# A fused decoder layer: small normalisations moved from VectorE to GpSimd, and the start, the row loads and the last sets reordered

**Profiler page.** One profiled execution on the slowest core, in us unless ns is written; L12 is line 12 of the kernel. 1 busy time (PEld: TensorE's weight loads), 2 busy tenths in 40 slices (PEclk: granted clock), 3 DMA queues, 4 the chain that ended last, 5 costly groups with the idle time before them and its releaser, 6 DMA issues.

```text
span 424.3 us, 10753 instructions
## 1 busy us (share of the span) xinstructions
PE 373.2 (88%) x3081; PEld 337.5 (80%) x3081; DVE 300.3 (71%) x1016; ACT 320.4 (76%) x1104; POOL 300.1 (71%) x382
## 2 busy tenths in 40 slices
PE   2789999999999999999998999957899899879740
PEld 1578998988989889889797897946889899869630
DVE  4766879889888878998687878766253343358846
ACT  5398789788788798888888888867787677867702
POOL 6886767767776787579989789765447678877710
PEclk9899999999999999999999999999999999999965
DMA  7999600000000000000100000016456775687421
GB/s 229 297 414 358 192 2 15 0 15 15 2 12 15 1 15 2 15 14 15 32 18 26 20 15 31 12 39 174 136 158 167 209 209 155 190 272 217 119 93 37
DMA packets 34013, 41.94 MB, mean 99 GB/s; under 512 B 4386, under 2 KB 22852, under 8 KB 33956
## 3 DMA queue, kind: packets, MB, share of 16 engines
q1 hardware_dynamic: 31264, 35.92, 28.2%
q0 software_dynamic: 2496, 5.25, 3.4%
q10 hardware_dynamic: 196, 0.08, 0.1%
HBM read 25.89 MB, written 15.34 MB: 97 GB/s over the span
## 4 chain that ended last, share of the span: by engine, by line
PE 55%; DVE 12%; POOL 11%; issue 8%; ACT 7%; DMA 4%; SPq 2%; ACTq 1%; DVEq 0%; POOLq 0%
PE ps L1279 8%; PE ps L1343 6%; PE ps L1355 6%; PE ps L1299 5%; PE ps L1444 5%; PE ps L1287 5%; PE ps L1254 4%; PE ps L1233 3%; PE ps L1235 3%; PE ps L1234 3%; ACT probs L555 3%; POOL x_slots L709 2%; POOL probs L724 2%; DMA x_in<-x_slots 2%; POOL rot L720 2%
## 5 line engine op out<-in xcount | busy, mean ns | idle before, releaser
L555 ACT ACTIVATE probs<-ps,negmax 128x128 f32<-128x128 f32 x256 | 90.8, 370 | 14.5 <-DVE negmax L843 13.6
L521 ACT ACTIVATE g_sb<-ps,vec_cols 128x128 f32<-128x128 f32 x184 | 57.4, 365 | 18.5 <-PE ps L1343 17.9
L1279 PE MATMUL ps<-kT,qT 128*128 128x128 f32 x512 | 68.5, 277 | 0.0
L724 POOL TENSOR_TENSOR probs<-probs,rden 128x512 f32<-128x512 f32 x64 | 66.7, 1043 | 2.3 <-DVE rden L848 2.2
L1279 PEld LDWEIGHTS ps<-kT,qT 128*128 128x128 f32 x512 | 63.6, 192 | 1.7
L739 POOL DMA_INDIRECT y_tokens<-y_out,y_to x46 | 45.9, 997 | 24.0 <-DVE y_out L991 18.9
L719 POOL TENSOR_TENSOR rot<-rope_cos,rope_sin 128x256 f32<-128x256 f32 x64 | 46.8, 731 | 18.6 <-DVE rope_sin L838 18.2
L562 ACT ACTIVATE probsT<-ps 128x512 f32<-128x512 f32 x64 | 38.7, 605 | 26.3 <-PE ps L1287 26.2
L1343 PE MATMUL ps<-xT,w_in 128*128 128x128 f32 x368 | 56.3, 276 | 1.2 <-ACT g_sb L521 1.2
L1355 PE MATMUL ps<-w_sb,g_sb 128*128 x368 | 56.1, 275 | 0.2 <-DVE y_out L991 0.2
L555 ACT ACTIVATION_READ_ACCUMULATOR probs<-ps,negmax 128x1 f32 x256 | 53.1, 208 | 0.0
(11 more groups left out here) (148 smaller groups left out, 863.2 us busy)
## 6 DMA issues: line engine op xcount, KB each, us to landing
w_in<-in_L_ffn_w_dram SPq DMA_DIRECT2D x46, 256.0 KB, 3.3
x_slots<-zeros SPq DMA_DIRECT2D x8, 680.0 KB, 8.6
x_slots<-zeros SPq DMA_DIRECT2D x8, 408.0 KB, 8.0
x_in<-x_slots SPq DMA_DIRECT2D x46, 68.0 KB, 3.0
y_pair<-y_tokens SPq DMA_DIRECT2D x8, 256.0 KB, 3.6
w_sb<-in_L_attn_w_qkv_dram SPq DMA_DIRECT2D x6, 256.0 KB, 4.7
ctx_in<-in_ctx_dram SPq DMA_DIRECT2D x16, 64.0 KB, 1.8
ctxT_in<-in_ctx_t_dram SPq DMA_DIRECT2D x16, 64.0 KB, 2.0
```

The costliest lines, as they stand in the source:

```text
L521: ins = act.activation(g_sb[:, u % 2, f, :], h_ps[which][:, j * SLOTS:(j + 1) * SLOTS], ACT.Gelu, bias=vec_cols[:, bass.ds(e * FT + (2 + f ...
L555: e = act.activation(probs[:, t, h, :], score_ps[t % 2][:, h * N:(h + 1) * N], ACT.Exp, bias=negmax[:, t, h:h + 1], accum_out=den[:, t, h: ...
L724: pool.tensor_tensor(probs[:, t, :, :], probs[:, t, :, :], rden[:, t, :].unsqueeze(2).to_broadcast([128, 4, N]), ALU.mult).then_inc(s_prob ...
L1279: ins = pe.matmul(score_ps[t % 2][:, j * N:(j + 1) * N], qT[:, r, side, pair, :], kT[:, r, pair, :], start=True, stop=True)
```

**Old kernel.**

| what | value |
|---|---|
| median of 3 runs | 427.54 us (424.19 to 428.96) |
| profiled execution | 426.16 us, span 424.3 us |
| PE busy | 373.2 us, 88% of the span |
| VectorE (DVE) busy | 300.3 us, 71% |
| ScalarE (ACT) busy | 320.4 us, 76% |
| GpSimd (POOL) busy | 300.1 us, 71% |
| chain that ended last | PE 55%, DVE 12%, POOL 11%, issue 8%, ACT 7%, DMA 4% |

**Reference program.**

```
x = layernorm(x + attn(x))          # attn has its own layer norm (gamma, beta), 16 heads of 64, rotary q and k
x = layernorm(x + cross(x, ctx))    # one head of 128, causal mask, keys = values = ctx
x = layernorm(x + moe(x))           # 8 experts, top 2, hidden 512, gelu, then an affine layer norm
# rotate(t) = concat([t1 * cos - t2 * sin, t2 * cos + t1 * sin])
```

**Patch.** Six things are altered together. (1) The three 128x128 normalisations of a turn (`xc`, `x1`, and `x2` in `x_all`) are done by GpSimd instead of VectorE. (2) The copies of the head outputs from PSUM, done by VectorE in turns below 8 and by ScalarE from 8 on, are done by VectorE in all turns. (3) A rotation is one GpSimd instruction over 512 columns, with the halves of `rope_sin` read in reverse order, instead of two over 256. (4) At the start `gamma`, `beta` and `b1` come already transposed from the host in one load, without a PE transpose and a VectorE copy; the memsets and the low parts of `w_qkv` are dealt out anew. (5) The `w1` loads of the first six tiles, and of the first tile of the second group, are issued before the wait for the scattered rows; ScalarE's first gelus are placed one slot later. (6) The fifth set of pairs is mixed after the last tile instead of between tiles 43 and 45, and the pairs of the last six sequences are loaded and waited for one sequence at a time, each in a PSUM bank of its own.

```
@@ GpSimd
-                pool.tensor_tensor(o[:, :, 0, :], co[:, :, 0, :], si[:, :, 1, :], ALU.add)
-                pool.tensor_tensor(o[:, :, 1, :], co[:, :, 1, :], si[:, :, 0, :], ALU.add).then_inc(s_rot, 1)
+                pool.tensor_tensor(o, co, si[:, :, ::-1, :], ALU.add).then_inc(s_rot, 1)
+
+            def normed(norm, n, dst, src):
+                pool.wait_ge(norm.s_rstd, n)
+                return pool.tensor_scalar(dst, src, norm.mv[:, 0, 0:1], norm.rstd[:, 0:1], ALU.subtract, ALU.mult)
...
                 if t.has(0):
                     normalise(b, 0)
+                if t.has(-3):
+                    normed(norm_2, b - 2, x_all[:, b - 3, 0:D], y2[:, :]).then_inc(s_x2, 1)
...
+                if b == -3:
+                    pool.memset(zeros[:, :], 0.0).then_inc(s_zeros, 1)
...
+                if t.has(-1):
+                    after(pool, s_turned, made(b + 2, B + 1))
+                    after(pool, s_y2, b - 2)
+                    normed(norm_1, b, x1[:, t.ring(-1), :], y1[:, :]).then_inc(s_x1, 1)
+                if t.has(3):
+                    after(pool, s_turned, b + 2)
+                    normed(norm_x, b + 4, xc[:, t.ring(3), :], x_all[:, b + 3, 0:D]).then_inc(s_xc, 1)
                 drain(b, 3)
...
+            k = FIRST_SETS - 1
+            norm_f.root(pool, k + 1, WIDE, k % Z_RING * WIDE)
+            norm_3.root(pool, k + 1, WIDE, k % Z_RING * WIDE)
@@ VectorE
-            dve.memset(zeros[:, :], 0.0).then_inc(s_zeros, 1)
-            dve.memset(ones[:, :], 1.0)
-            for buf in sums:
-                dve.memset(buf[:, 0:PAD, :], 0.0)
+            dve.memset(qT[0:HD, :, 1, :, :], 0.0).then_inc(s_blank, 1)
...
+                if b == -1:
+                    wqkv_low(3)
...
-                    normed(norm_2, b - 2, x_all[:, b - 3, 0:D], y2[:, :]).then_inc(s_x2, 1)
...
+                if b == -2:
+                    wqkv_low(1)
...
-                    normed(norm_x, b + 4, xc[:, t.ring(3), :], x_all[:, b + 3, 0:D]).then_inc(s_xc, 1)
-                if t.has(-1):
-                    normed(norm_1, b, x1[:, t.ring(-1), :], y1[:, :]).then_inc(s_x1, 1)
...
-                    dve.wait_ge(s_vecT, 1)
-                    dve.tensor_copy(vec_cols[:, :], probsT_ps[:, 0:2 + E * FT]).then_inc(s_vec, 1)
...
-                norm_f.moments(dve, mixed, at)
+                norm_f.moments(dve, mixed, at, None if k < FIRST_SETS else SETS[k][0] - GROUPS[1][0])
...
+            mix(FIRST_SETS - 1)
+            centre(FIRST_SETS - 1)
+            add_residual(FIRST_SETS - 1)
             last_norm(FIRST_SETS - 1)
@@ ScalarE
+            act.dma_start(vec_cols[:, :], vecs).then_inc(s_vec, 16)
+            act.dma_start(ident[:, :], masks[0]).then_inc(s_ident, 16)
...
+                if (b, slot) == (B, 1):
+                    begin_gelu()
@@ SyncE
             sp.wait_ge(s_tiles, 1)
+            for u in range(W_RING):
+                load_w1(u)
             for c in range(3):
                 sp.wait_ge(s_scattered[c], SCATTERED[c])
...
                     sp.wait_ge(s_tiles, 2)
+                    load_w1(u)
...
-            for k in range(FIRST_SETS, len(SETS)):
-                pair(k)
+            for n in range(GROUPS[1][0], B):
+                late_pair(n)
@@ TensorE
-            pe.wait_ge(s_first, 16 * 4)
-            pe.transpose(probsT_ps[:, 0:2 + E * FT], vec_rows[:, :], ident[0:2 + E * FT, 0:2 + E * FT]).then_inc(s_vecT, 1)
+            pe.wait_ge(s_ident, 16)
@@ constants
-VECTOR_LOWS, POOL_LOWS = [0, 2, 3], [1, 4, 5]
+VECTOR_LOWS, POOL_LOWS = [0, 1, 3, 4], [2, 5]
-ACT_HEADS = 8
+ACT_HEADS = B + 1
-PAIRS_AFTER = 33
-MIX_AT = {0: 31, 1: 34, 2: 37, 3: 40, 4: 43}
+PAIRS_AT = [33, 36, 39, 42, 44]
+MIX_AT = {0: 31, 1: 34, 2: 37, 3: 40}
```

More of the change, by code:

```diff
@@ L95, in after, with decoder_kernel @@
         eng.wait_ge(sem, count)
-def decoder_kernel(nc, x, ctx_kv, ln_gamma, ln_beta, w_qkv, w_out, b_out, gate_w, gate_b,
-                   w1, b1, w2, b2, ffn_g, ffn_b, rope, masks, route, ctx_t, out):
+def decoder_kernel(nc, x, ctx_kv, w_qkv, w_out, b_out, gate_w, gate_b,
+                   w1, w2, b2, ffn_g, ffn_b, rope, masks, route, ctx_t, vecs, out):
     with ExitStack() as stack:
@@ L124, in decoder_kernel @@
         xt_ps = ps[:, 4, 0:SLOTS]
-        mix_ps = [ps[:, 2, 0:WIDE * D], ps[:, 6, 0:WIDE * D], ps[:, 7, 0:WIDE * D]]
+        mix_ps = [ps[:, bank, 0:D] for bank in (2, 6, 7, 0, 1, 4)]
         ident = sb("ident", [128, 128])
@@ L141, in decoder_kernel @@
         ropes = sb("ropes", [128, 2, 2, HD])
-        vec_rows = sb("vec_rows", [2 + E * FT, 128])
         vec_cols = sb("vec_cols", [128, 2 + E * FT])
@@ L245, in __init__, with moments @@
                 self.tiles_done = 0
-            def moments(self, dve, tiles, at=0):
+            def moments(self, dve, tiles, at=0, made=None):
                 k = len(tiles)
@@ L251, in moments @@
                 for t, tile in enumerate(tiles):
+                    if made is not None:
+                        dve.wait_ge(s_mixed_pe, made + t + 1)
                     dve.bn_stats(self.stats[:, at + t, :], tile).then_inc(self.s_stats, 1)
@@ L281, in decoder_kernel @@
         s_x = [sem("x_first_loaded"), sem("x_rest_loaded")]
-        s_first = sem("ident_and_vectors_loaded")
+        s_ident = sem("ident_loaded")
         s_rope = sem("rope_tables_loaded")
@@ L301, in decoder_kernel @@
         s_cross = sem("cross_out_made")
-        s_vecT = sem("vec_transposed")
-        s_vec = sem("vec_cols_made")
+        s_vec = sem("vec_cols_loaded")
         s_half = sem("half_set")
@@ L363, in decoder_kernel @@
         s_y_out = [sem(f"tile_out_scattered_{n}") for n in range(Y_RING)]
-        s_paired = [sem(f"pairs_loaded_{k}") for k in range(len(SETS))]
+        s_paired = [sem(f"pairs_loaded_{k}") for k in range(FIRST_SETS)]
+        s_paired_late = [sem(f"late_pairs_loaded_{n}") for n in range(GROUPS[1][0], B)]
         s_gated = sem("first_expert_gated")
@@ L445, in load @@
                 row = sp.value_load(row_of[g][0:1, t:t + 1]).with_bounds(min_val=0, max_val=ROWS[g] - SLOTS)
-                e = sp.value_load(expert_of[g][0:1, t:t + 1]).with_bounds(min_val=0, max_val=E - 1)
                 after(sp, s_xt, u - RING + 1)
@@ L449, in load, with load_w1 @@
                 sp.dma_start(x_in[:, n, :], x_slots[g][bass.ds(row, SLOTS), :]).then_inc(s_x_in[n], 16)
+            def load_w1(u):
+                g, t = group_of(u)
+                e = sp.value_load(expert_of[g][0:1, t:t + 1]).with_bounds(min_val=0, max_val=E - 1)
                 after(sp, s_h, 2 * (u - W_RING) + 2)
@@ L462, in pair, with late_pair @@
                 sp.dma_start(y_pair[:, n0:n1, :, :].rearrange("p n j d -> p n (j d)"), src).then_inc(s_paired[k], 16)
+            def late_pair(n):
+                src = y_tokens[TAKEN + 2 * N * n:TAKEN + 2 * N * (n + 1)].rearrange("(p j) d -> p (j d)", p=N)
+                sp.dma_start(y_pair[:, n, :, :].rearrange("p j d -> p (j d)"), src).then_inc(s_paired_late[n - GROUPS[1][0]], 16)
             def store(k):
@@ L483, in _ @@
                 load(u)
-                if u == PAIRS_AFTER:
+                if u >= W_RING and u != FIRST[1]:
+                    load_w1(u)
+                if u == PAIRS_AT[0]:
                     scattered(TILES[0])
-                if PAIRS_AFTER <= u < PAIRS_AFTER + FIRST_SETS:
-                    pair(u - PAIRS_AFTER)
+                if u in PAIRS_AT:
+                    pair(PAIRS_AT.index(u))
             for k in range(FIRST_SETS - 1):
@@ L509, in _ @@
             wqkv_high(0)
-            wqkv_high(1)
-            act.wait_ge(s_vec, 1)
+            act.wait_ge(s_vec, 16)
             def turned_copy(u):
@@ L527, in begin, with begin_gelu @@
                 turned_copy(1)
+            def begin_gelu():
                 act.wait_ge(s_tiles, 1)
@@ L605, in iteration @@
                 if b == -2:
-                    for c in range(2, 6):
+                    for c in range(1, 6):
                         wqkv_high(c)
@@ L675, in _ @@
                         gate_first(k)
+            gate_first(FIRST_SETS - 1)
             act.activation(table[:, :], euler[:, :], ACT.Sqrt)
@@ L686, in _ @@
         def _(pool):
-            pool.memset(qT[HD:128, :, 0, :, :], 0.0)
-            pool.memset(qT[0:HD, :, 1, :, :], 0.0).then_inc(s_blank, 1)
-            pool.wait_ge(s_blank, 1)
+            pool.memset(qT[HD:128, :, 0, :, :], 0.0).then_inc(s_blank, 1)
+            pool.wait_ge(s_blank, 2)
             pool.wait_ge(s_half, 1)
@@ L766, in iteration @@
                 if b == -1:
-                    for c in POOL_LOWS[1:]:
-                        wqkv_low(c)
+                    wqkv_low(5)
                 if t.has(0):
@@ L777, in iteration @@
                     norm_x.root(pool, b + 4)
+                if b == -3:
+                    pool.memset(zeros[:, :], 0.0).then_inc(s_zeros, 1)
                 if b == -2:
-                    wqkv_low(POOL_LOWS[0])
```

(53 more changed lines are left out.)

**Outcome.** The edit cost 1.6% of the run time.

The changed kernel takes 434.12 us (median of 4 runs, 432.89 to 437.73) against 428.25 us for the kernel before (median of 4): a ratio of 1.0163, 95% interval 1.0114 to 1.0212. It is slower, by 1.6%. The profiled execution took 435.25 us with a span of 433.4 us.

What follows compares the result with a forecast made beforehand. TensorE was taken to bound 48 to 150 us, so only its idle time elsewhere could be won: start 2, turns from 8 on 1.5, turn 16 2, tail 2, sum 7.5 us, giving 420 us, range 413.5 to 425.5.

Steps and rivals of the forecast that it cites:

- The mis-sized term: Turns from 8 on: three GpSimd normalisations near 0.47 us, joined rotations giving back 0.8 us a turn; gain 1.5 us.
- The step that failed: 150 to 250 us: TensorE's 2.5 us idle time taken as ceiling of the gain, with GpSimd ending slightly heavier.
- the rival: Turns 10 to 15: scatter-filled GpSimd becomes the limit; if joined rotation saves nothing, 8 us lost, about 432 us; slower 0.07.
- VectorE's relief: From 48 to 150 us: TensorE practically never idle, so the lighter VectorE buys nothing there.
- The start: Second projection, begun at 10.45 us, comes forward through vector loads, shorter memsets and newly dealt low parts; 2 us gained.
- Turn 16: Probability copy no longer behind the first gelus, w1 no longer queued with the rows; 2 us of 8 idle gained.
- The tail: After the last tile: last tiles end about 1 us earlier without set 4, VectorE starts on single sequences; 2 us gained.

**Why the prediction was wrong.**

It forecast 420 us, 7.5 us faster; the kernel took 434.12 us against 428.25, 1.6% slower. The main cause is the three normalisations on GpSimd in the turns in which it also scatters rows four times. With them alone added to the old kernel it took 434.89 us against 427.18; with them alone taken back out of the changed kernel, 426.21 against 427.18; with them taken back only from turn 10 on, 426.22 against 426.88.

**The mis-sized term.** The gain of 1.5 us in the turns from 8 on rested on GpSimd ending "slightly heavier". The prediction priced a normalisation on GpSimd at 0.47 us, from a tensor-tensor addition over the same 128 columns. As a tensor-scalar instruction with two operands per partition it took 0.80 us. So GpSimd got 2.4 us a turn in place of 1.4, less 4 x (1.46 - 1.28) = 0.7 us from the joined rotations (0.8 foretold): 1.7 us more a turn where 0.6 was counted.

**The step that failed.** TensorE's idle time from 150 to 250 us, 2.5 us, was taken as the ceiling of a gain, and GpSimd's added work stood in the sum at nothing; it was weighed only in the rival. GpSimd was busy 81.3 of 100 us there, but that average mixes turns with four scatters with turns that have fewer or none. Call a step the time from one turn's output projection on TensorE to the next turn's. From turn 10 to 11, before and then after (length, busy us of PE, PEld, DVE, ACT, POOL, then clock, DMA share, GB/s):

```profile
195.25:212.95 17.70, 16.95 (x141) 15.01 (x140) 13.32 (x42) 14.93 (x54) 16.51 (x22) 1.00 0.08 25
196.50:215.66 19.16, 16.95 (x141) 15.02 (x140) 12.43 (x41) 13.97 (x52) 18.24 (x21) 1.00 0.07 22
```

Before the change GpSimd was busy 16.51 us there, and the issue of the scatters took 4 x 0.17 us more: 17.2 of 17.70 us, so it had 0.5 us left. After the change it is 18.24 + 0.7 of 19.16 us, and GpSimd waits for no other engine. The step grew by 1.46 us, for 1.7 us more of GpSimd's work. The steps from 13 to 15, with four scatters too, grew by 0.74 and 0.89 us; GpSimd still waits for VectorE in these, 1.1 and 1.4 us after the change. TensorE's idle time from 150 to 250 us rose from 2.5 to 5.0 us in place of falling.

**The rival that was named.** A GpSimd filled by scatters in turns 10 to 15 was the prediction's way to slower, with 432 us; slower by over 1% was given 0.07. The mechanism was right. Its condition was wrong: it was tied to the joined rotation saving nothing, but that saved nearly what was estimated, and the normalisations' price did the harm. That its 432 us lies near the 434.12 is in part luck: it counted 8 us in five or six turns and half of the other gains, where four steps lost 5.5 us and hardly any gain came.

**TensorE slowed beside it.** In the changed kernel TensorE waits 2.19 us for a softmax division, until 228.84 us, and a fall of its granted clock followed. By windows of 1 us in the changed kernel (length, busy us of PE, PEld, DVE, ACT, POOL, then clock, DMA share, GB/s):

```profile
228.00:229.00 1.00, 0.17 (x2) 0.17 (x2) 1.00 (x2) 0.00 (x0) 1.00 (x2) 1.00 0.20 70
229.00:230.00 1.00, 1.00 (x9) 1.00 (x9) 1.00 (x6) 0.47 (x1) 1.00 (x2) 0.85 0.00 0
230.00:231.00 1.00, 1.00 (x4) 0.69 (x3) 1.00 (x2) 1.00 (x5) 1.00 (x2) 0.50 0.00 0
```

It stayed at 0.50, the 1.2 GHz level, until about 233 us. A wait of 2.17 us that ended at 209.66 us was followed by no fall. Before the change the longest such wait of these turns was 1.1 us and the clock stayed at 1.00. What the fall cost can be read, because in the run with the old order of w1 loads and gelus put back, which has the same instructions in this step, the clock did not fall. The step from turn 11 to 12 before, in the changed kernel, and in that run:

```profile
212.95:231.62 18.67, 17.55 (x148) 15.60 (x146) 15.79 (x49) 15.51 (x55) 16.75 (x22) 1.00 0.08 24
215.66:236.78 21.12, 18.93 (x147) 17.05 (x146) 16.04 (x48) 14.62 (x53) 19.99 (x24) 0.92 0.07 21
214.32:234.15 19.83, 17.54 (x147) 15.60 (x146) 15.65 (x48) 14.54 (x53) 18.87 (x22) 1.00 0.07 23
```

Of the 2.45 us that this step lost, 1.16 came at full clock, from waiting for GpSimd, and the other 1.29 with the slow clock: TensorE was busy 18.93 us for work that took 17.54.

**VectorE's relief.** It was real (277 us busy in place of 300) and bought nothing: from 48 to 150 us TensorE bounds the turns, as the prediction said (busy 101.8 of 102 us before, and 16.78 us a turn with any division of the work), and from turn 10 to 12 of the changed kernel GpSimd does.

**The start, 2 us foretold: nothing.** The new loads and the new deal of memsets and low parts were to bring the second projection forward; it began at 10.42 us (before 10.45). The first normalisation, now on GpSimd, stands behind the memset of the zeros that moved there too, and took 1.22 us there; TensorE gets it at 7.03 us in place of 6.70, as the prediction feared (timeline of the changed kernel):

```profile
4.44 1.24 POOL L797 MEMSET zeros<- 128x1360 f32 x1
5.66 1.22 POOL L737 TENSOR_SCALAR xc<-x_all,norm_x_mv,norm_x_rstd 128x128 f32<-128x128 f32 x1
...
7.03 0.45 PE L1291 MATMUL ps<-ident,xc 128*128 128x128 f32 x1 [7.03 <-POOL xc L737]
```

**Turn 16, 2 us foretold: nothing.** The gain was to come from w1 loads that no longer queue with the rows, and from a probability copy that no longer stands behind the first gelus. But what the first loads wait for last is the tile list (which rows and which expert each tile takes): before the change it was ready at 284.80 us and the scatters had landed at 284.19, after it both came at 291.0. So w1 gets no head start. The list is ready at 291.00 us after the change, and the six w1 loads then take SyncE first, before the rows (timeline of the changed kernel):

```profile
291.71 4.94 SPq L455 DMA_DIRECT2D w_in<-in_L_ffn_w_dram  x6
...
297.23 2.74 SPq L449 DMA_DIRECT2D x_in<-x_slots  x4
...
300.17 0.30 PE L1355 MATMUL ps<-ident,x_in 128*128 128x128 f32 x1 [1.27 <-DMA x_in<-x_slots]
```

The rows are asked for 6.2 us after the list is ready (before: 284.80 to 286.23 us, 1.4), and TensorE waits 1.27 us for them. With the w1 loads and the gelus both put back in their old order the kernel took 433.82 us, which is not told from 434.12; the two were not tried apart.

The step from turn 15 to 16 took 14.93 us before and 16 to 18 in every other run. Two causes show. Before the change, then with only the normalisations moved, with the two half rotations put back into the changed kernel, and in the changed kernel itself:

```profile
285.74:300.67 14.93, 11.11 (x105) 9.88 (x105) 7.77 (x27) 10.65 (x39) 6.38 (x8) 1.00 0.65 170
293.42:309.98 16.56, 12.74 (x105) 11.51 (x105) 4.39 (x25) 10.95 (x39) 7.97 (x10) 0.90 0.55 165
293.31:309.41 16.10, 11.54 (x105) 10.02 (x105) 5.59 (x27) 10.38 (x33) 8.58 (x10) 1.00 0.54 169
292.54:310.40 17.86, 12.87 (x105) 11.18 (x105) 5.59 (x27) 10.37 (x33) 8.60 (x10) 0.90 0.57 154
```

With only the normalisations moved TensorE's waits inside the step are those of before (0.45, 0.48 and 2.12 us), and all of the 1.63 us more are slower matmuls (busy 12.74 us in place of 11.11) at a mean clock of 0.90. With the new order at full clock the step is 1.2 us longer, with a wait for the rows (0.65 us) and one for the first gelu (1.05). The changed kernel has both. Why the clock fell in this step in some traces and not in others stays open. None of this decides the time: with the normalisations on GpSimd only below turn 10 the step is 17.82 us, and the kernel takes 426.22.

**The tail, 2 us foretold:** the gain was to come from mixing set 4 later and from single sequences. 1.5 us came, 29.0 to 27.5 us from the last tile's transpose to the end; with only the normalisations moved, so with the old tail, it was 29.0 again. The whole change with the normalisations back on VectorE from turn 10 on has a ratio of 0.9969 (0.9933 to 1.0005) to the kernel before, not clear of no change.

**What to carry to other kernels.**

Before moving work to an engine, add up that engine's instructions over the single turn in which it does most, and compare the sum with that turn's length: here 81% busy over 100 us hid steps in which GpSimd had 0.5 us left of 17.70. Price an instruction by a row of the same kind (tensor-scalar against tensor-tensor), not only of the same size. If the target is full only in some turns, move the work in the others only: with that split the loss was gone, though nothing clear was gained either. And read the granted clock of a step before putting its growth down to waits: half of one step's loss here was slow matmuls.

**What the runs showed of the hardware that was not expected.**

On GpSimd, over 128x128 fp32, subtract-and-multiply by two per-partition operands took 0.79 to 0.80 us and an addition of two tensors 0.465; two additions over 256 columns took 1.46 us, and one over 512, with the halves of one operand read in reverse order, 1.28.

On VectorE the same normalisation took 0.35 us at 5.05 us of the trace before, when GpSimd had nothing to do, and 1.14 us (`xc`) in the turns. When the rotations on GpSimd were joined and the normalisations were on VectorE, the two others lengthened: 0.64 to 1.03 us (`x1`) and 0.68 to 0.90 (`x2`). The traces show when such an instruction ends: 0.08 to 0.09 us after a GpSimd instruction does, in 39 of 48 cases before the change and in 42 of 48 with the normalisations put back; all the others took 0.33 to 0.35 us. Here `x1` beside a half rotation before, and beside a joined one with the normalisations put back:

```profile
133.00 0.73 POOL L719 TENSOR_TENSOR rot<-rope_cos,rope_sin 128x256 f32<-128x256 f32 x1
133.05 0.77 DVE L858 TENSOR_SCALAR x<-y,norm_mv,norm_rstd 128x128 f32<-128x128 f32 x1
```

```profile
134.93 1.28 POOL L733 TENSOR_TENSOR rot<-rope_cos,rope_sin 128x512 f32<-128x512 f32 x1
134.97 1.32 DVE L872 TENSOR_SCALAR x<-y,norm_mv,norm_rstd 128x128 f32<-128x128 f32 x1
```

So it does not end before the GpSimd instruction beside it does, and a longer one holds it longer. The Trainium skill, SBUF — State Buffer, "Who interferes with whom", says that a VectorE instruction in a two-port mode, which a `tensor_scalar` can enter, contends with GpSimd for a shared pair of ports: the one that issues first holds the pair for its whole instruction, and the other blocks. The ends 0.08 us behind GpSimd's agree with that, but no run here separates the ports from other causes, or shows which mode the instruction was in. Moving such work to GpSimd saves VectorE its wait, and still cost more here, because GpSimd was the engine without room.
